# Attention scores and contexts issued in five groups a layer instead of twelve

**Profile.** The page is one execution under the profiler, slowest core; times in us unless marked ns, Lnnn a source line. Parts: engine busy times, 40 slices in busy tenths (PEclk is TensorE's granted clock), DMA queues, the critical chain, the costliest instruction groups (busy, mean ns, idle before and its releaser), DMA issues.

```text
span 682.7 us, 11425 instructions
## 1 busy us (share of the span) xinstructions
PE 664.6 (97%) x4322; PEld 611.1 (90%) x4322; DVE 495.7 (73%) x1185; ACT 389.7 (57%) x708; POOL 16.5 (2%) x31
## 2 busy tenths in 40 slices
PE   8999999999999999999999999999999999999994
PEld 6898999999999998888888988899988889888894
DVE  7987859587786877778773786559697637865493
ACT  4344654647474656156574775567675747756561
POOL 1000000000000000020000000000000000000000
PEclk9999999999999999999999999999999999999998
DMA  8734445372635334265521335203664222452001
GB/s 343 276 125 177 142 183 209 125 270 110 254 124 200 139 116 171 108 207 204 189 90 71 112 135 191 87 10 132 228 228 163 116 70 89 147 201 88 1 1 46
DMA packets 15121, 100.29 MB, mean 147 GB/s; under 512 B 2485, under 2 KB 2658, under 8 KB 5986
## 3 DMA queue, kind: packets, MB, share of 16 engines
q1 hardware_dynamic: 12032, 89.18, 36.3%
q0 software_dynamic: 1936, 9.86, 3.8%
q10 hardware_dynamic: 1106, 0.61, 0.4%
HBM read 98.83 MB, written 0.81 MB: 146 GB/s over the span
## 4 chain that ended last, share of the span: by engine, by line
issue 58%; PE 26%; DVE 10%; ACT 4%; POOL 1%; DMA 1%; ACTq 0%; SPq 0%; POOLq 0%; DVEq 0%
PE bank L1285 6%; PE bank L1287 6%; PE bank L1286 6%; PE bank L1409 4%; DVE w_lo L738 2%; PE bank L1454 1%; ACT w_hi L413 1%; ACT elu L464 1%; POOL rs_out L363 1%; PE bank L1309 1%; PE bank L1306 1%; PE bank L1304 1%; ACT elu L469 1%; DVE prod L797 1%; DMA res<-in_x 1%
## 5 line engine op out<-in xcount | busy, mean ns | idle before, releaser
L738 DVE TENSOR_TENSOR w_lo<-raw,w_hi 128x2304 fp32r<-128x2304 f32 (+3 forms) x61 | 146.9, 2411 | 20.1 <-ACT w_hi L413 17.9
L413 ACT ACTIVATE w_hi<-raw 128x2304 fp32r<-128x2304 f32 (+3 forms) x77 | 154.8, 2031 | 7.7 <-PE bank L1309 7.4
L1285 PE MATMUL bank<-w_hi,act_hi 128*128 128x384 f32 x306 | 106.3, 348 | 4.3 <-DVE w_lo L738 1.5
L1287 PE MATMUL bank<-w_hi,act_lo 128*128 128x384 f32 x306 | 102.5, 335 | 0.0
L1286 PE MATMUL bank<-w_lo,act_hi 128*128 128x384 f32 x306 | 102.4, 335 | 0.0
L1285 PE MATMUL bank<-act_hi,w_hi 128*128 128x256 f32 x336 | 99.0, 295 | 0.0
L1286 PE MATMUL bank<-act_lo,w_hi 128*128 128x256 f32 x336 | 94.9, 282 | 0.0
L1287 PE MATMUL bank<-act_hi,w_lo 128*128 128x256 f32 x336 | 94.8, 282 | 0.0
L1285 PEld LDWEIGHTS bank<-act_hi,w_hi 128*128 128x128 f32 x336 | 64.0, 191 | 7.1 <-issue 5.7
L607 ACT ACTIVATE prob<-prob,nmax 128x256 f32<-128x256 f32 x96 | 47.7, 498 | 39.4 <-DVE nmax L1070 39.2
L1285 PEld LDWEIGHTS bank<-w_hi,act_hi 128*128 128x128 f32 x306 | 57.5, 188 | 9.8 <-issue 4.0
(11 more groups left out here) (200 smaller groups left out, 1201.5 us busy)
## 6 DMA issues: line engine op xcount, KB each, us to landing
raw<-in_slabs SPq DMA_DIRECT2D x71, 1152.0 KB, 5.1
av<-in_avec POOLq DMA_DIRECT2D x8, 768.0 KB, 4.5
bias<-dist_dram POOLq DMA_DIRECT2D x1, 2304.0 KB, 9.9
raw<-in_slabs SPq DMA_DIRECT2D x2, 672.0 KB, 4.2
raw<-in_slabs SPq DMA_DIRECT2D x2, 576.0 KB, 6.9
res<-in_x SPq DMA_DIRECT2D x2, 384.0 KB, 3.5
av<-in_a POOLq DMA_DIRECT2D x1, 768.0 KB, 4.5
out<-v_nat SPq DMA_DIRECT2D x2, 384.0 KB, 2.3
```

The costliest lines, as they stand in the source:

```text
L413: nc.scalar.activation(w_hi[0:rows, r, 0:n], raw[0:rows, r, 0:n], ACT.Copy)\
L738: nc.vector.tensor_tensor(w_lo[0:rows, r, 0:n], raw[0:rows, r, 0:n], w_hi[0:rows, r, 0:n].bitcast(F32), ALU.subtract)\
L1285: nc.tensor.matmul(to, a_hi, b_hi, start=start, stop=False)
L1287: return nc.tensor.matmul(to, a_lo, b_hi, start=False, stop=stop)
```

**Starting point.**

| what | value |
|---|---|
| time, median of 3 runs | 685.41 us |
| the profiled execution's own time | 684.37 us |
| its span in the profile | 682.7 us |
| TensorE (PE) busy | 664.6 us, 97% |
| VectorE (DVE) busy | 495.7 us, 73% |
| ScalarE (ACT) busy | 389.7 us, 57% |
| share of the 16 DMA engines, queue of the slabs | 36.3% |
| four attention layers | about 303 to 632 us |

**Task.**

```python
nx = t5_layer_norm(h, ln1[i])
q = (nx @ attn_q[i]).reshape(b, s, H, DK)
k = (nx @ attn_k[i]).reshape(b, s, H, DK)
v = (nx @ attn_v[i]).reshape(b, s, H, DK)
scores = jnp.einsum('bqhd,bkhd->bhqk', q, k) + bias
attn = jax.nn.softmax(scores, axis=-1)
ctx = jnp.einsum('bhqk,bkhd->bqhd', attn, v).reshape(b, s, H * DK)
h = h + ctx @ attn_o[i]
```

**Patch.** TensorE's calls are put in another order, so that scores and contexts stand next to each other: before, twelve places in a layer have a pair of scores or of contexts with something else on either side; after, there are five such places. So that they can be together, the scores of pairs 1 and 4 go to banks 4 and 5 in place of 2 and 3, `probT` has four buffers in place of two, and two pairs' contexts are put into the two halves of bank 6 and split by one instruction each of ScalarE and VectorE. The orders of ScalarE and VectorE are changed to fit. The number and sizes of the matmuls are the same. The output projection's last part is issued in two steps for its first two groups.

```diff
@@ -60,7 +60,8 @@
 
 FEATURE_BANK = (0, 1, 2, 7, 0, 1, 1, 7, 0, 1, 7, 0)
 VALUE_BANK = (7, 0, 1, 7)
-SCORE_BANK, TURN_BANK, CTX_BANK = 2, 4, 6
+SCORE_BANK = (2, 4, 2, 2, 4, 2)
+TURN_BANK, CTX_BANK = 4, 6
 PB = 4
 
 
@@ -161,7 +162,7 @@
         kT = sb("kT", [P, KC, N])
         v_nat = sb("v_nat", [P, NB, D])
         prob = sb("prob", [P, PB, NB, N])
-        probT = sb("probT", [P, 2, NB, N])
+        probT = sb("probT", [P, PB, NB, N])
         nmax = sb("nmax", [P, PB, NB])
         psums = sb("psums", [P, PB, NB])
         prec = sb("prec", [P, PB, NB])
@@ -611,14 +612,14 @@
             def probT_copy(ly, j):
                 for hd in (2 * j, 2 * j + 1):
                     act.wait_ge(pT_full, ly * H + (hd + 1))
-                    if hd >= 2:
-                        act.wait_ge(ctx_full, ly * (H // 2) + hd // 2)
-                    nc.scalar.activation(probT[:, hd % 2], halves(TURN_BANK + hd % 2), ACT.Copy).then_inc(pT_ready, 1)
-
-            def context_high(ly, j):
-                act.wait_ge(ctx_full, ly * (H // 2) + (j + 1))
-                nc.scalar.activation(hid_hi[:, j, :], bank[CTX_BANK][:, 0:N], ACT.Copy)\
-                    .then_inc(ctx_hi_ready, 1)
+                    if hd >= PB:
+                        act.wait_ge(ctx_full, ly * (H // 2) + hd // 2 - 1)
+                    nc.scalar.activation(probT[:, hd % PB], halves(TURN_BANK + hd % 2), ACT.Copy).then_inc(pT_ready, 1)
+
+            def context_high(ly, first, n):
+                act.wait_ge(ctx_full, ly * (H // 2) + (first + n))
+                nc.scalar.activation(hid_hi[:, first:first + n, :], halves(CTX_BANK)[:, 0:n, :], ACT.Copy)\
+                    .then_inc(ctx_hi_ready, n)
 
             for it in range(L // 2):
                 for par in range(2):
@@ -641,32 +642,30 @@
                     split_pos(it, p0 + 3)
                     split_pos(it, p0 + 4)
                     scores_exp(ly, 0)
-                    split_pos(it, p0 + 5)
                     value_copy(0)
                     scores_exp(ly, 1)
+                    split_pos(it, p0 + 5)
                     value_copy(1)
                     probT_copy(ly, 0)
+                    split_pos(it, p0 + 6)
+                    probT_copy(ly, 1)
                     scores_exp(ly, 2)
-                    context_high(ly, 0)
-                    probT_copy(ly, 1)
-                    split_pos(it, p0 + 6)
-                    context_high(ly, 1)
+                    context_high(ly, 0, 2)
+                    split_pos(it, p0 + 7)
                     probT_copy(ly, 2)
-                    split_pos(it, p0 + 7)
-                    context_high(ly, 2)
+                    context_high(ly, 2, 1)
                     scores_exp(ly, 3)
+                    scores_exp(ly, 4)
                     split_pos(it, p0 + 8)
-                    scores_exp(ly, 4)
                     value_copy(2)
+                    value_copy(3)
                     probT_copy(ly, 3)
+                    probT_copy(ly, 4)
                     scores_exp(ly, 5)
-                    value_copy(3)
-                    context_high(ly, 3)
+                    context_high(ly, 3, 2)
                     split_pos(it, p0 + 9)
-                    probT_copy(ly, 4)
-                    context_high(ly, 4)
                     probT_copy(ly, 5)
-                    context_high(ly, 5)
+                    context_high(ly, 5, 1)
                     if par == 1:
                         split_pos(it, p0 + 10)
                     norm_begin(m + 1, ln2(ly))
@@ -1068,7 +1067,7 @@
                         at = BW - 1 - P * (NB - 1 - qb)
                         back = slice(at, at - N if at >= N else None, -1)
                         ins = nc.vector.tensor_tensor_reduce(
-                            out=prob[:, b, qb, :], in0=halves(SCORE_BANK + hd % 2)[:, qb, :],
+                            out=prob[:, b, qb, :], in0=halves(SCORE_BANK[j] + hd % 2)[:, qb, :],
                             in1=bias[:, hd, back], scale=-1.0, scalar=BIG, op0=ALU.add, op1=ALU.min,
                             accum_out=nmax[:, b, qb:qb + 1])
                     ins.then_inc(max_ready, 1)
@@ -1083,11 +1082,11 @@
                                                       prec[:, b, qb:qb + 1], None, ALU.mult)
                     ins.then_inc(p_ready, 1)
 
-            def context_low(ly, j):
-                dve.wait_ge(ctx_hi_ready, ly * (H // 2) + (j + 1))
-                nc.vector.tensor_tensor(hid_lo[:, j, :], bank[CTX_BANK][:, 0:N],
-                                        hid_hi[:, j, :].bitcast(F32), ALU.subtract)\
-                    .then_inc(ctx_lo_ready, 1)
+            def context_low(ly, first, n):
+                dve.wait_ge(ctx_hi_ready, ly * (H // 2) + (first + n))
+                nc.vector.tensor_tensor(hid_lo[:, first:first + n, :], halves(CTX_BANK)[:, 0:n, :],
+                                        hid_hi[:, first:first + n, :].bitcast(F32), ALU.subtract)\
+                    .then_inc(ctx_lo_ready, n)
 
             def add_blocks(m, weight, announced, scale=False):
 
@@ -1164,41 +1163,40 @@
                     evict(3)
                     split_half(it, p0 + 3, 0)
                     evict(4)
-                    scores_max(ly, 0)
                     split_half(it, p0 + 3, 1)
                     evict(5)
+                    scores_max(ly, 0)
+                    scores_max(ly, 1)
+                    split_half(it, p0 + 4, 0)
                     scores_norm(ly, 0)
-                    split_pos(it, p0 + 4)
-                    scores_max(ly, 1)
+                    scores_norm(ly, 1)
+                    split_half(it, p0 + 4, 1)
+                    evict(6)
                     split_half(it, p0 + 5, 0)
-                    scores_norm(ly, 1)
+                    evict(7)
+                    split_half(it, p0 + 5, 1)
                     scores_max(ly, 2)
-                    evict(6)
-                    split_half(it, p0 + 5, 1)
+                    context_low(ly, 0, 2)
                     scores_norm(ly, 2)
-                    context_low(ly, 0)
-                    evict(7)
-                    split_half(it, p0 + 6, 0)
-                    context_low(ly, 1)
-                    split_half(it, p0 + 6, 1)
                     evict(8)
                     evict(9)
+                    split_half(it, p0 + 6, 0)
+                    split_half(it, p0 + 6, 1)
+                    evict(10)
+                    context_low(ly, 2, 1)
+                    scores_max(ly, 3)
+                    scores_max(ly, 4)
+                    evict(11)
+                    scores_norm(ly, 3)
                     split_half(it, p0 + 7, 0)
-                    context_low(ly, 2)
+                    scores_norm(ly, 4)
                     split_half(it, p0 + 7, 1)
-                    evict(10)
-                    scores_max(ly, 3)
-                    evict(11)
-                    scores_max(ly, 4)
-                    scores_norm(ly, 3)
-                    scores_norm(ly, 4)
+                    split_pos(it, p0 + 8)
                     scores_max(ly, 5)
-                    split_pos(it, p0 + 8)
+                    context_low(ly, 3, 2)
                     scores_norm(ly, 5)
-                    context_low(ly, 3)
                     split_pos(it, p0 + 9)
-                    context_low(ly, 4)
-                    context_low(ly, 5)
+                    context_low(ly, 5, 1)
                     add_blocks(m + 1, ln2(ly),
                                [(o_part, ly * 2 + 1), (slab_used, pair_slab(it, p0 + 7)),
                                 (o_part, ly * 2 + 2), (slab_used, pair_slab(it, p0 + 8))])
@@ -1526,13 +1524,15 @@
 
             def scores(ly, j):
 
-                if j:
-                    pe.wait_ge(max_ready, ly * H + 2 * j)
+                if j == 4:
+                    pe.wait_ge(pT_ready, ly * H + 6)
+                elif j >= 2:
+                    pe.wait_ge(max_ready, ly * H + (2, 6, None, 8)[j - 2])
                 pe.wait_ge(qk_ready, ly * 12 + (j + 4 if j < 3 else j + 7))
                 for qb in range(NB):
                     for b in range(2):
                         rows = slice(b * DK, (b + 1) * DK)
-                        last = nc.tensor.matmul(halves(SCORE_BANK + b)[:, qb, :],
+                        last = nc.tensor.matmul(halves(SCORE_BANK[j] + b)[:, qb, :],
                                                 qT[rows, j, qb * P:(qb + 1) * P], kT[rows, j, :],
                                                 start=True, stop=True)
                         if qb == NB - 1:
@@ -1549,19 +1549,20 @@
                                                        prob[:, hd % PB, qb, kb * P:(kb + 1) * P], ident[:, :])
                     last.then_inc(pT_full, 1)
 
-            def context(ly, j):
-
-                if j:
-                    pe.wait_ge(ctx_lo_ready, ly * (H // 2) + j)
-                pe.wait_ge(v_ready, ly * 4 + (2 if j < 3 else 4))
```

(56 more changed lines are left out.)

**Estimate beforehand.** TensorE was taken to set the time in the attention layers (busy 78.63 of 79.00 us in the first). Terms: 685.4 - 8.8 (joins) + 3.2 (new waits) - 0.4 (context 4's wait) = 679.4 us; stated 679.2 us, range 676 to 683.

**Effect.** The kernel now needs 0.79% less time.

The changed kernel takes 680.06 us (median of four runs, 679.12 to 680.39) against 685.33 us before (685.11 to 685.48): a ratio of 0.9921, with a 95% interval of 0.9904 to 0.9938. That is 5.3 us less.

A forecast was written before the change was run, and what follows sets the result against it.

The forecast's parts named there:

- two joins of scores to scores: TensorE, each layer: score groups that now touch each save 0.40 us, the price of entering and leaving half-array matmuls.
- two joins of contexts to contexts: TensorE, each layer: context groups that now touch each save 0.40 us, a price taken from a pair of scores.
- three joins of unlike shape: TensorE, each layer: scores (64 rows) touching contexts (64 columns) save 0.20 us each, as the shape still changes once.
- wait of pair 4's turn for its bank: Head 8's turn waits about 0.5 us a layer while ScalarE copies values, then head 6's turned probabilities from the bank.
- last turn late: Each layer: the last pair's scores come later, so its turn is perhaps 0.3 us late.
- pair 4's context no longer waits: Each layer: a wait of context 4 for its copy goes away, some 0.1 us.
- The step that carried the forecast: Scores alone cost 1.25 us against 0.85 us for their records; about 0.40 us is entering and leaving the half array.
- Both new waits: Pair 4's turn for its bank and the late last turn: together 0.8 us a layer, 3.2 us in all.
- The strongest way to the other side: Joins save nothing, loss belonging to each operand change; new waits reach 1 us a layer: 689 us; slower given 0.05.

**Why the prediction was right.**

The prediction was 679.2 us in a range of 676 to 683; the kernel took 680.06 us, 5.3 us less than before. The main cause of the 5.3 us is that TensorE changes less often between whole-array and half-array matmuls: five times in and out a layer in place of twelve. It is never idle for long in the attention layers (78.63 of 79.00 us busy in the first), so each change of shape that goes away shortens the kernel at once. Each layer's attention stretch became 1.34 us shorter, 5.4 us in four layers, and the rest of the kernel did not move. With two pairs' scores put behind each other in one place of the kernel before, the stretch shrank by 0.41 us and the kernel took 684.03 against 685.48 us; with one context put next to scores it shrank by 0.19 us; with the four buffers alone by nothing (685.21 us).

Point by point, in us of one layer (a join is a place where two groups that stood apart now touch; a turn is the transposition of a pair's probabilities on TensorE, which ScalarE then copies out of two PSUM banks):

| term | forecast | measured | how |
|---|---|---|---|
| two joins of scores to scores | 0.80 | 0.76 to 0.82 | 1.25 us alone, 0.87 us as the second of a group; 0.41 us for one join alone |
| two joins of contexts to contexts | 0.80 | 0.60 | 1.21 us alone, 0.91 us as the second |
| three joins of unlike shape | 0.60 | 0.57 | 0.19 us with one such join alone |
| wait of pair 4's turn for its bank | -0.5 | -0.62 | 0.54 us before it, 0.08 us within it |
| last turn late | -0.3 | -0.22 | 1.26 us against 1.03 us busy |
| pair 4's context no longer waits | 0.1 | 0.20 | 1.28 us against 1.09 us busy, its start 0.01 us late |
| sum | 1.5 | 1.34 measured; the terms add up to 1.29 to 1.35 | |

- The step that carried the forecast, that a score group costs 0.40 us over the rate of its records and that this price goes with a like join, held. Its 0.40 us came out right with some luck: the records were taken to follow each other at an even 0.107 us with a first one of 0.38 us, but they run in pairs at 0.215 us, and the seven steps that were divided contain the 0.105 us by which the second pair is late. The step held as well that unlike joins save half of it, because the shape still changes once: 0.19 us.
- The mis-sized term is the join of contexts: the price was taken from a group of scores, 0.40 us, and a join of contexts saves 0.30 us. A context alone loses only 0.35 us, since its second pair of records is 0.05 us late where that of scores is 0.105 us late, and another 0.05 us stays at the second context inside the joined group. That is 0.2 us a layer, 0.8 us in all, and the largest miss; the wait of pair 4's context, forecast at 0.1 us and worth 0.20 us, made up for half of it. The terms forecast give 679.4 us; the 679.2 us stated has no term for the difference.
- Both new waits, of pair 4's turn for its bank and of the last turn for its probabilities, were foreseen and came. They were forecast as 0.8 us a layer and are 0.84. For the first the forecast counted ScalarE's copy of the values, then that of the turned head; the time came out (1.41 us from one turn's start to the next, 1.4 forecast), but the values delayed the copy by 0.04 us only, and the wait is that of copying one head out of its bank. With the scores of the last pair put between the two turns, both vanished and the kernel took 677.32 us, 2.7 us less than as changed, although one unlike join was given up. So about two fifths of what the regrouping earned (0.84 of 2.2 us a layer) was given back through an order that let two turns meet in two banks and brought the last scores late.
- The strongest way to the other side, that the loss belongs to every change of operands, is refuted for the scores: with score matmuls over all 128 rows, fp32 as before and in the same places, entry and exit cost nothing (1.72 us for eight records at 0.215 us). The turns show the same in the kernel before: full array, fp32, 0.87 us for eight records at 0.109 us.

The Trainium skill, page "TensorEngine Tiling (Array Packing)", section "Key Properties", says that a change of tiling mode, as opposed to a change of tile within a mode, drains the engine. The traces here agree: the two heads' tiles alternate within a group at 0.215 us for two records with no loss, while going in and out costs 0.38 to 0.40 us. The page gives no figure.

Not tried: the context joins by themselves in the kernel before, and a layer in which all contexts form one group. The contexts' 0.30 us is read from the timeline, not from a run of its own. Nor had the new orders of ScalarE and VectorE a run of their own; the account above leaves them the 0.20 us of pair 4's context and at most some 0.05 us more.

**What to carry to other kernels.**

On a saturated TensorE, count how often matmuls change between whole-array and half-array shapes, and put like shapes next to each other; rows next to columns is worth half. Price it from the cadence, not from busy time: start of the last matmul before the group to start of the second after it, less two regular cadences. Before gathering, look at what each member needs from a slower engine, since members of a group that share a buffer wait for each other where they did not when they stood apart, here for a copy of 0.59 us with only the other head's turn of 0.44 us to hide it, and 0.50 of the 0.54 us would have been waited with ScalarE free; a member of another kind between them may cost less than the wait.

**What the runs showed that was not expected.**

- The loss at a change is not one gap but four small steps. For scores alone: 0.09 us more before the first record, 0.105 us more between the first and the second pair of records, 0.10 us more on the way out, and 0.10 us more at the projection's second matmul.
- Going from 64 columns to 64 rows costs the first step out (1.02 us from context to scores, as from a context to a projection) and the late second pair of the scores; what is saved is the late start (0.09 us) and the late second matmul behind the group (0.10 us).
- The part ahead of the layers, the same code in all kernels, ended between 301.65 and 304.06 us in the profiled executions, while within each kernel the stretches of layers 0 and 2, and those of layers 1 and 3, agreed within 0.03 us, and all four agreed within 0.01 us between the kernel before and the one with four buffers. Differences of a few tenths of a microsecond are to be read from stretches between fixed instructions, not from spans.
